# Norms of finished blocks inside the attention loops, and the first layer's shared expert beside the chain that chooses experts

### What is the reference?

```python
def _layernorm(x, axis=-1, eps=1e-05): ...          # (x - mean) / sqrt(var + eps)

def _L0_ffn_ref(hidden_states, gate_w, sh_gate, sh_up, sh_down, rt_gate, rt_up, rt_down):
    def _swiglu(x, wg, wu, wd):
        return jax.nn.silu(x @ wg) * (x @ wu) @ wd
    logits = x @ gate_w
    top_val, top_id = jnp.max(logits, -1, keepdims=True), jnp.argmax(logits, -1)
    xs = x * jax.nn.sigmoid(top_val)
    ...                                              # routed: the chosen one of 8 experts on xs
    shared = _swiglu(x, sh_gate, sh_up, sh_down)     # 128 -> 256 -> 128
    return shared + routed

def _L3_ffn_ref(x, ...):
    def _rmsnorm(x, g):
        return x * jax.lax.rsqrt(jnp.mean(x * x, axis=-1, keepdims=True) + 1e-06) * g
    h = x + _attention(_rmsnorm(x, g1), wq, wk, wv, wo)     # causal, 16 query and 4 key heads
    return h + _moe(_rmsnorm(h, g2), router_w, router_b, w1, w2, w3)

x = x + jnp.tanh(g_xattn[0]) * _L0_xattn_ref(ctx, ctx, _layernorm(x), ...)
x = x + jnp.tanh(g_ffn[0]) * _L0_ffn_ref(_layernorm(x), ...)
...                                                  # layer 1
x = x + jnp.tanh(g_xattn[2]) * _L2_xattn_ref(_layernorm(x), ctx, ...)
x = x + jnp.tanh(g_ffn[2]) * _L2_ffn_ref(_layernorm(x), ...)
x = x + jnp.tanh(g_xattn[3]) * _L3_xattn_ref(_layernorm(x), ctx, ctx)
x = x + jnp.tanh(g_ffn[3]) * _L3_ffn_ref(_layernorm(x), ...)
```

### What was edited?

In `attention16`, VectorE takes `bn_stats` and `bn_aggr` of each finished block of `x`, and GpSimd computes the power and writes the normed block to `xn`, five blocks behind the query masks. In layer 3 GpSimd also computes the combined factor of layer norm and rms norm, and ScalarE writes the rms-normed block. In `attention_l3`, ScalarE squares and sums each finished block, GpSimd computes the power, and ScalarE writes the scaled block. `Norm` goes from `ffn_inputs` and `l3_inputs`, and the scaling of `l3q` on GpSimd goes from `l3_inputs` to `l2_inputs`. The shared expert goes from the head of `experts(0)` into `ffn_inputs(0)`, where GpSimd makes the product of its two halves.

```diff
@@ attention16, GpSimd
+                    def norm_rows(b):
+                        mean, var, one = moments[:, b, 0:1], moments[:, b, 1:2], slice(b, b + 1)
+                        n = 1 if rms is None else 2
+                        gp.wait_ge(s_mv, b + 1)
+                        gp.tensor_scalar(rstd[:, b, 0:1], var, EPS, None, ALU.add).then_inc(s_rr, 1)
+                        if rms is not None:
+                            gp.tensor_scalar(rstd[:, b, 1:2], var, 1.0 + RMS_EPS, EPS * RMS_EPS, ALU.mult, ALU.add)\
+                                .then_inc(s_rr, 1)
+                        gp.wait_ge(s_rr, n * (b + 1))
+                        gp.tensor_tensor(rstd[:, b, 0:n], rstd[:, b, 0:n], stat[:, 5, 0:n], ALU.pow).then_inc(s_rs, 1)
+                        gp.wait_ge(s_rs, b + 1)
+                        if rms is not None:
+                            gp.tensor_scalar(less_mean[:, one], mean, rstd[:, b, 1:2], -1.0, ALU.mult, ALU.mult)\
+                                .then_inc(s_lm, 1)
+                        gp.tensor_scalar(xn[:, b, :], x[:, b, :], mean, rstd[:, b, 0:1], ALU.subtract, ALU.mult)
+
+                    lag = 5
                     mask_keys(0)
                     mask_keys(1)
                     for b in range(NB):
                         mask_queries(b)
                         if b + 2 < NB:
                             mask_keys(b + 2)
+                        if b >= lag:
+                            norm_rows(b - lag)
+                    for b in range(NB - lag, NB):
+                        norm_rows(b)
@@ attention16, VectorE
+                    def statistics(b):
+                        v.wait_ge(s_res, b + 1)
+                        if b >= 2:
+                            v.wait_ge(s_mv, b - 1)
+                        v.bn_stats(block_stats[:, b % 2, :], x[:, b, :]).then_inc(s_bs, 1)
+
+                    def moments_of(b):
+                        v.wait_ge(s_bs, b + 1)
+                        v.bn_aggr(moments[:, b, :], block_stats[:, b % 2, :]).then_inc(s_mv, 1)
+
                     def step(i, has):
...
                             join_queries(i)
+                        if has(i - 4):
+                            statistics(i - 4)
                         if has(i + 1) and i >= 0:
                             maxima(i + 1, 0)
+                        if has(i - 4):
+                            moments_of(i - 4)
                         if has(i - 2):
                             normalise(i - 2)
@@ attention16, ScalarE (layer 3 only)
+                    def rms_norm(b):
+                        s.wait_ge(s_lm, b + 1)
+                        s.activation(rms[:, b, :], x[:, b, :], ACT.Identity, scale=rstd[:, b, 1:2],
+                                     bias=less_mean[:, b:b + 1])
@@ ffn_inputs, VectorE
-                    if layer == 3:
-                        norm.vector(v, ch, xn[:], work2, 1e-6, centre=False, ready=s_xn)
-                    else:
-                        norm.vector(v, ch, x[:], xn[:], 1e-5, ready=s_xn)
...
                     place(v, ch, CHOICES[layer], both3, s_cnt, s_seen, s_found)
+                    if layer == 0:
+                        for c in range(NC):
+                            v.wait_ge(s_down, c + 1)
+                            xc = part(x, c).rearrange("p t d -> p (t d)")
+                            v.scalar_tensor_tensor(out=xc, in0=ps[down_banks[c]][:], scalar=tg["f", 0], in1=xc,
+                                                   op0=ALU.mult, op1=ALU.add)
@@ ffn_inputs, GpSimd
-                    norm.gpsimd(g)
+                    if layer == 0:
+                        for u in range(UNITS):
+                            g.wait_ge(s_act, 2 * u + 2)
+                            g.tensor_tensor(sh_hid[:, u, :], sh_gate[:, u % 2, :], sh_up[:, u % 2, :], ALU.mult)\
+                                .then_inc(s_hid, 1)
@@ ffn_inputs, TensorE (gate_up(u): two 128x512 products; down(c): eight 128x128 products)
+                    if layer == 0:
+                        pe.wait_ge(s_w["misc"], 16 * 3)
+                        gate_up(0)
                     pe.wait_ge(s_m, 1)
                     pe.matmul(ps[4][:, 0:NB * kk], upto[:], both, start=True, stop=True)
                     pe.matmul(ps[4][:, 256:256 + NB * kk], ones[:], both, start=True, stop=True).then_inc(s_cnt, 1)
...
+                    if layer == 0:
+                        for u in range(1, 6):
+                            gate_up(u)
+                        down(0)
                     for k in range(CHOICES[layer]):
                         find_tokens(pe, TILES[layer], k, k == CHOICES[layer] - 1, s_seen, s_found)
+                    if layer == 0:
+                        gate_up(6)
+                        gate_up(7)
+                        for c in range(1, NC):
+                            down(c)
@@ ffn_inputs, ScalarE
-                    norm.scalar(s, xn[:])
...
                     if layer == 0:
                         s.activation(stat[:, 8, :], stat[:, 7, :], ACT.Tanh, scale=0.5).then_inc(s_th, 1)
+                        for u in range(UNITS):
+                            ...
+                            s.activation(sh_gate[:, u % 2, :], gate, ACT.Silu).then_inc(s_act, 1)
+                            s.activation(sh_up[:, u % 2, :], up, ACT.Copy).then_inc(s_act, 1)
@@ experts: the shared expert's instructions are taken out on TensorE, ScalarE and VectorE
-                        for c in range(NC):
-                            for h in range(HALVES):
...
-                            if c:
-                                down(c - 1)
-                        down(NC - 1)
-                        pe.wait_ge(s_sx, NC)
@@ l3_inputs
-                    norm.vector(v, ch, x[:], xn[:], 1e-5)
-                    rms.vector(v, ch, xn[:], work2, 1e-6, centre=False, ready=s_xn)
@@ attention_l3, ScalarE
                         for j in (1, 0):
                             if has(i):
                                 copy_turned(i, j)
+                        if has(i - 2):
+                            squares(i - 2)
+                        if has(i - 3):
+                            rms_norm(i - 3)
+
+                    def squares(b):
+                        s.wait_ge(s_res, b + 1)
+                        s.activation(rms[:, b, :], xn[:, b, :], ACT.Square, accum_out=moments[:, b, 0:1])\
+                            .then_inc(s_sq, 1)
+
+                    def rms_norm(b):
+                        s.wait_ge(s_rs, b + 1)
+                        s.activation(rms[:, b, :], xn[:, b, :], ACT.Copy, scale=rstd[:, b, 0:1])
@@ attention_l3, GpSimd, called as root(i - 3) at the end of each step
+                    def root(b):
+                        gp.wait_ge(s_sq, b + 1)
+                        gp.tensor_scalar(rstd[:, b, 1:2], moments[:, b, 0:1], 1.0 / P, RMS_EPS, ALU.mult, ALU.add)\
+                            .then_inc(s_ms, 1)
+                        gp.wait_ge(s_ms, b + 1)
+                        gp.tensor_tensor(rstd[:, b, 0:1], rstd[:, b, 1:2], stat[:, 5, 0:1], ALU.pow).then_inc(s_rs, 1)
```

More of the change, by code:

```diff
@@ L171, in build @@
         oT_s = sb("oT_s", [P, 1024])
-        stage = sb("stage", [P, 2, 256])
+        block_stats = sb("block_stats", [P, 2, 6])
+        moments = sb("moments", [P, NB, 2])
+        rstd = sb("rstd", [P, NB, 2])
+        less_mean = sb("less_mean", [P, NB])
         tiny = sb("tiny", [P, 64])
@@ L530, in _ @@
                     g.tensor_tensor(x[:], x[:], over(b_row["l2o"], NB), ALU.add)
+                    g.wait_ge(s_w["att3"], 16 * 4)
+                    g.tensor_scalar(l3q, l3q, 0.125, None, ALU.mult)
                 @block.scalar
@@ L562, in _, with attention16 @@
                     turned(0, 4, qT, "l2q_g", "l2q_b")
-        def attention16(keys, values, out_w, gate, scale):
+        rms_rows = {"attention": kv[:, 4096:6144].rearrange("p (b d) -> p b d", b=NB),
+                    "experts": ctxT.rearrange("p (b d) -> p b d", b=NB)}
+        EPS, RMS_EPS = 1e-5, 1e-6
+        def attention16(keys, values, out_w, gate, scale, rms=None):
             s_zero, s_wide, s_km, s_s, s_mx, s_t, s_qa, s_qm, s_sc, s_exp, s_vp = (
@@ L581, in attention16 @@
                 sem("normed_turned"), sem("normed_copied"), sem("projected"), sem("residual"))
+            s_bs, s_mv, s_rs, s_rr, s_lm = (sem("block_statistics"), sem("block_moments"), sem("block_rstd"),
+                                            sem("rms_terms"), sem("rms_factors"))
             km = [kv[:, i * 512:(i + 1) * 512] for i in range(2)]
@@ L845, in step @@
                             place_values(i + 1)
+                        if has(i - 6) and rms is not None:
+                            rms_norm(i - 6)
                     steps(step)
+                    if rms is not None:
+                        for b in range(NB - 2, NB):
+                            rms_norm(b)
         def strided(ap, dims):
@@ L1181, in ffn_inputs @@
```

(85 more changed lines are left out.)

### What did one profiled run look like?

One profiled execution on the slowest core, in us unless ns is written; L12 is line 12 of the kernel. 1 busy time (PEld: TensorE's weight loads), 2 busy tenths in 40 slices (PEclk: granted clock), 3 DMA queues, 4 the chain that ended last, 5 costly groups with the idle time before them and its releaser, 6 DMA issues. The chain is left out here.

```text
span 1387.5 us, 23744 instructions
## 1 busy us (share of the span) xinstructions
PE 993.3 (72%) x8398; PEld 707.4 (51%) x8398; DVE 819.4 (59%) x1660; ACT 570.6 (41%) x1633; POOL 532.0 (38%) x507
## 2 busy tenths in 40 slices
PE   4996597169999955655995499216965999984491
PEld 2564354057777743543664355104534777763250
DVE  4676534755555595694775555355775666655632
ACT  3454134144455533033552256113543666671160
POOL 3342123533333374022331144453425666651344
PEclk9898599579999956875996589657996999995595
DMA  9100112300000010000001122110000000000122
GB/s 329 41 2 13 38 27 62 117 0 1 2 1 2 1 18 0 13 28 1 1 3 31 69 56 70 48 32 1 2 1 1 2 2 2 2 2 0 47 61 75
DMA packets 36433, 41.83 MB, mean 30 GB/s; under 512 B 3448, under 2 KB 30464, under 8 KB 35504
## 3 DMA queue, kind: packets, MB, share of 16 engines
q1 hardware_dynamic: 31312, 28.84, 6.7%
q0 software_dynamic: 4864, 9.97, 2.9%
q10 hardware_dynamic: 144, 1.50, 0.3%
HBM read 30.34 MB, written 9.96 MB: 29 GB/s over the span
## 5 line engine op out<-in xcount | busy, mean ns | idle before, releaser
L1428 POOL DMA_INDIRECT oT_s<-token_rows,token_of x88 | 86.0, 977 | 208.4 <-POOLq L1198 111.5
L746 DVE TENSOR_REDUCE kv<-bank 128x8 f32<-128x1024 f32 x96 | 116.9, 1223 | 66.5 <-PE bank L646 66.5
L817 ACT ACTIVATE work<-bank 128x1024 f32<-128x1024 f32 x96 | 98.2, 1023 | 133.4 <-PE bank L655 133.4
L302 PE MATMUL bank<-small,xn 128*128 128x128 f32 x144 | 33.9, 411 | 140.5 <-DVE xn L260 71.7
L646 PE MATMUL bank<-kv,qT 32*128 32x512 f32 x384 | 112.9, 713 | 15.5 <-POOL kv L618 15.5
L2036 POOL TENSOR_TENSOR work<-work,tiny 128x512 f32<-128x512 f32 x64 | 66.4, 1040 | 124.6 <-DVE tiny L1942 124.5
L626 POOL TENSOR_TENSOR kv<-kv,small 128x512 f32<-128x512 f32 x48 | 50.0, 1042 | 152.5 <-DVE kv L754 152.5
L287 POOL TENSOR_TENSOR stat<-stat 128x4 f32<-128x4 f32 x52 | 52.2, 1024 | 143.6 <-DVE stat L253 137.7
L302 PEld LDWEIGHTS bank<-small,xn 128*128 128x128 f32 x144 | 27.0, 217 | 145.5 <-DVE xn L1683 52.4
L2499 ACT ACTIVATE work<-bank,tiny 128x128 f32<-128x128 f32 x256 | 91.7, 424 | 15.3 <-DVE tiny L2437 15.3
L655 PE MATMUL bank<-kv 32*128 32x256 f32 x512 | 77.4, 420 | 0.5 <-ACT work L817 0.5
(11 more groups left out here) (370 smaller groups left out, 2736.1 us busy)
## 6 DMA issues: line engine op xcount, KB each, us to landing
sorted_y<-kv SPq DMA_DIRECT2D x22, 256.0 KB, 2.3
token_rows<-work SPq DMA_DIRECT2D x2, 1024.0 KB, 5.1
arena_a<-in_l_w_dram SPq DMA_DIRECT2D x2, 1024.0 KB, 7.0
work<-in_l_rows_dram SPq DMA_DIRECT2D x1, 2048.0 KB, 9.0
small<-in_small_dram ACTq DMA_DIRECT2D x1, 1468.0 KB, 6.4
oT_s<-token_rows,token_of POOLq DMA_INDIRECT x88, 2.6
two_T<-in_ctxT_dram SPq DMA_DIRECT2D x1, 1024.0 KB, 11.3
arena_a<-in_l_gate_dram SPq DMA_DIRECT2D x1, 1024.0 KB, 9.1
```

The lines of the kernel that those rows point to most:

```text
L302: ins = pe.transpose(ps[bank][:, t * P:(t + 1) * P], src[:, c * TPC + t, :], ident[:])
L746: v.tensor_reduce(at, banks[:, 2 * h:2 * h + 2, :].rearrange("p g (j k) -> p g j k", j=4), AX_X, ALU.max, negate=True).then_inc(s_mx, 1)
L817: s.activation(prob[b % 2][:, h * 1024:(h + 1) * 1024], banks[:, 4:6, :].rearrange("p g k -> p (g k)"), ACT.Exp, scale=scale)\
L1428: g.indirect_dma_start(tile_in[:, j % GROUP, :], None, token_rows[layer], bass.IndirectOffsetOnAxis(ap=token_of[:, j:j + 1], axis=0))\
```

### How fast was the old version?

| | |
|---|---|
| median of 3 runs | 1391.96 us (1389.37 to 1393.98) |
| profiled execution: its own time, span | 1389.33 us, 1387.5 us |
| mean granted TensorE clock | 0.824 |
| TensorE matmul busy | 993.3 us (72%) |
| VectorE busy | 819.4 us (59%) |
| ScalarE busy | 570.6 us (41%) |
| GpSimd busy | 532.0 us (38%) |

### Faster or slower?

New time over old: 0.985, so faster.

| | before | after |
|---|---|---|
| median | 1391.53 us (4 runs) | 1370.61 us (1369.45 to 1372.39, 4 runs) |
| profiled execution: own span | 1387.5 us | 1367.6 us |
| mean granted TensorE clock | 0.824 | 0.837 |
| GpSimd busy | 532.0 us | 622.0 us |

The ratio is 0.985, with a 95% interval of 0.983 to 0.987: 20.9 us faster. The forecast was 1368 us.

A forecast was written before the change was run, and what follows sets the result against it. No engine bounds the whole kernel; norm chains between stages, the shared expert ahead of the expert loop and the loops taking the moved work set the time. 1392 - 39 + 4 + 11 = 1368 us, range 1356 to 1382 us.

The forecast's parts named there:

- norm ahead of layer 0's router: Before layer 0's router transposes TensorE waits 9.12 us; only the last block's chain stays, so about 6 us go.
- the same in layer 2: Layer 2's norm ahead of its router: as much saved as in layer 0, about 6 us.
- two norms ahead of layer 3's causal attention: Layer 3 runs two norms in a row, 16.77 us of waiting; 13 us expected off.
- norm ahead of layer 3's router: The norm ahead of layer 3's router gives back 2 us.
- shared expert: Layer 0, ahead of the expert loop: five units fit beside the choosing chain, about 11 us stay; 12 us off.
- 16-head loops: GpSimd's norm, some 2.3 us, barely fits its 2.81 us gap; 0.1 us charged for each of 48 blocks, 4 us.
- causal loop of layer 3: No room between ScalarE's copies and exponentials; square and scaled copy cost about 0.7 us in 16 blocks, 11 us lost.
- TensorE's weight load: In layer 3's causal loop it waits on ScalarE's output copy, given as evidence that the loop has no room.
- The strongest way to slower: GpSimd's norm delays each query mask 0.5 us, causal loop loses 1.5 us a block: 1401 us; chance of slower 0.03.

### Why the forecast of 1368 us held, and where its terms were off

The change took the kernel from 1391.5 to 1370.6 us, a ratio of 0.985 (0.983 to 0.987). The main cause is that the norms left the gaps between stages for engines that idled inside the attention loops. With the shared expert alone put back, so that only the norms' move is left, the kernel took 1378.3 us against 1390.6 us before: 12.3 us net. The move of the shared expert brings the rest: 7.7 us between the medians of the kernels with and without it, 8.0 us in their traces.

The forecast summed 39 us of gains and 15 us of costs, 24 us; measured were 20.9 us. That it came within 3 us is in part luck: the terms below measure 26.4 us of gains and 8.3 us of costs, so gains and costs were both forecast too large, and the errors offset each other. Term by term, from the traces of before and after:

| term | forecast | measured |
|---|---|---|
| norm ahead of layer 0's router | -6 | -5.2 (last sum into `x` to first transpose: 8.7, now 3.5 us) |
| the same in layer 2 | -6 | -5.2 (8.7, now 3.5 us) |
| two norms ahead of layer 3's causal attention | -13 | -9.6 (last sum into `x` to the stage's start: 21.6, now 12.0 us) |
| norm ahead of layer 3's router | -2 | -2.7 (last sum to the experts: 49.2, now 46.5 us) |
| shared expert | -12 | -3.7 in this pair of traces (first tiles at full clock before, at half clock after); -8.0 where both had half clock |
| 16-head loops | +4 | 0 in the first two, +1.5 in the third (0.9 at its start, 0.5 at its last sum) |
| causal loop of layer 3 | +11 | +6.8 (204.6 us up to the last sum, before 197.8 us) |

**GpSimd's and VectorE's gaps in the 16-head loops** were read rightly. The forecast put a block's norm at 2.3 us without working it out; it takes about 1.8 us on GpSimd in layer 0 and 2.60 us in layer 3, the gap there is 2.81 us, and the periods did not change (4.99 and 4.85 us). The charge of 0.1 us for each of 48 blocks, which is 4.8 us and stands in the sum as 4, did not come; 1.5 us did, all of it at the start and the end of the third loop.

**The two norms of layer 3** were the first term of wrong size. The forecast took it that only the last block's chain would be left. But GpSimd runs five blocks late and needs 2.54 us for each, while the pipeline's last blocks are finished quickly (the last two sums into `x` are 0.8 us apart). It ends 7.1 us after `x` is finished; in layer 0, with 1.76 us for a block, it ends 3.2 us after.

**The shared expert** was the step that missed most, 12 us forecast. The forecast let five of the eight units run beside the chain that chooses experts and charged nothing for GpSimd's products there. The product of 128x512 values runs against VectorE's choosing chain: VectorE's operations with both operands in SBUF, or copies and scalar operations from SBUF, wait until the product ends, 1.26 us in place of 0.17 us. The chain grew from 13.2 to 18.1 us. With the products cut to 16 columns it was 13.2 us again, and the kernel took 1364.7 us. Behind the late chain TensorE had also idled 3.9 us, and its next two units took 5.8 us in place of 3.7 us. The chain (4.9 us), these units (2.1 us) and the slow first tiles (3.2 us, below) account for more than the 8.3 us that the term missed. The Trainium skill, in "SBUF — State Buffer", section "Who interferes with whom", says that VectorE and GpSimd share one pair of ports as an exclusive lock, which the second to come waits for, and that a reduction or an instruction with at most one SBUF input outside the two-port modes is free of it. The trace agrees: an instruction with one PSUM operand and a reduction kept their 0.29 us beside a product.

**The tiles' clock** was no term of the forecast. In the changed kernel TensorE idles 4.7 us before the first tile, the granted clock in the 8.5 us behind that is 0.50, and the first three tiles take 2.8 us each in place of 1.75 us: 3.2 us. With the wait filled by three products the clock stayed at 1.00 and the kernel took 1366.2 us. This loss does not need the shared expert's move, though: with the shared expert put back and only 1.7 us of idleness, the clock in the profiled execution also fell to 0.54.

**The causal loop** was judged rightly in effect: it had no room between ScalarE's copies and its exponentials. The forecast named TensorE's weight load, which waits 0.81 us for ScalarE's output copy, as the sign of that. It left out that TensorE itself was busy for the whole period, 11.39 of 11.39 us; which of the two set the period before is not separated by any run. With the two instructions added TensorE idles 0.49 us in each block for that copy. They delay the exponentials by 0.59 us, not the 0.7 us assumed, and the longer period, 11.92 in place of 11.39 us, is full only from the fourth block on. Moved in front of the copies, where ScalarE idles 3.7 us, the same two instructions left the period at 11.39 us, TensorE was busy throughout again, and the kernel took 1363.5 us.

**The strongest way to slower**, a GpSimd norm that outgrows its gap and a causal loop that loses 1.5 us a block, did not happen, though in layer 3 the norm came within about 0.1 us of the next mask; the causal loop lost 0.53 us a block. Some 1.8 us of the 19.9 us between the two profiled spans lie in stages that the change does not touch and were not looked into.

### What carries over to other kernels?

Work moved out of a serial stretch into a pipelined loop is free where the engine waits, and costs nearly its length in every block (here 0.53 of 0.59 us) where the engine has no slack: ask in which of the engine's gaps it stands, not only whether it has one. A late engine's backlog comes due when the pipeline drains, so check the time for one block against the pace of the last blocks. Before work is given to an idle GpSimd, look at whether a chain of small VectorE operations on SBUF runs beside it.

### What did the runs show of the hardware?

- GpSimd's power took 0.57 us for 128x1 values, 0.73 us for 128x2 and about 1.02 us for 128x4; a subtraction and multiplication with two pointer scalars took 0.81 us for 128x128. VectorE's `bn_stats` of 128x128 took 0.29 us and `bn_aggr` 0.18 us.
- GpSimd's 128x512 product of two tiles in SBUF took 1.27 us, beside VectorE's chain and also where VectorE was idle (at 165.16 us); the masks of that size took 1.04 us in the loops. What makes the difference was not looked into.
- In two kernels with the same TensorE work and the same 1.69 us of idleness just before, the granted clock stayed at 1.00 in one and fell to 0.54 in the other. What decided it was not found; the kernel with the lower clock ranges over 5 us in four executions, of which only the slowest was profiled.
